# The node work between two graph layers placed in the last 98 units of the first layer

## The diff under test

The stage `middle` goes. Its work becomes a class `Nodes` whose steps (three blocks each, 33 steps) are spread over the last units of the first layer: step j begins at unit 786 + 3j, and its parts follow with lags of up to 21 units, so that the last parts come after the last unit. Both are in one block of the program, without a barrier between them. The last 136 units are written out instead of looped. Rows of x for the first 24 steps are loaded and biased from unit 744 on, in memory that the buffers of the edge codes had. To make room in PSUM, the score, weight and sum tiles of a unit have one bank each instead of two, for all 880 units; the waits that go with them ask for the unit before instead of the one two before. Normalization and the bfloat16 parts of q are made by ScalarE instead of VectorE, a block's 512 results are taken from PSUM in one instruction instead of three, the skip product and its residual come from one weight matrix (identity added), and the stores are issued by SyncE instead of GpSimd.

```diff
-    def __init__(self, nc, st, a, edge_codes):
+    def __init__(self, nc, buffers, st, a, edge_codes):
...
-        self.rows = st.sb("h_rows", [P, EDGE_ROWS, self.n], BF16)
+        self.rows = buffers.sb("h_rows", [P, EDGE_ROWS, self.n], BF16)
...
+def store_unit(nc, sp, k, u, j, agg):
+    blk = sp.value_load(k.ureg[0:1, j, 1:2], min_val=0, max_val=BLOCKS - 1)
+    store_sums(nc, sp, u, j, j % RING, blk, agg)
...
+class Nodes:
...
+    def load_sums(self, eng, j):
+        if j >= self.aggs:
+            eng.wait_ge(self.y_done, j - self.aggs + 1)
+            gate(eng, self.sp_passed)
+        eng.dma_start(self.agg[:, j % self.aggs, :, :, :].rearrange("p b h c -> p b (h c)"), step_rows(self.agg0, j)).then_inc(self.agg_in[j % self.aggs], 16)
+    def store_rows(self, eng, j):
+        o = j % NBLK
+        eng.wait_ge(self.rows_done, NBLK * (j + 1))
+        gate(eng, self.sp_passed)
+        eng.dma_start(step_rows(self.kv_table, j), self.rows[:, o, :, D:3 * D]).then_inc(self.stored_n[o], 16)
+        eng.dma_start(step_rows(self.node1, j), self.rows[:, o, :, 3 * D:]).then_inc(self.stored_n[o], 16)
...
+    def attention(self, dve, j):
+        att = self.agg[:, j % self.aggs, :, :, 0:C]
+        dve.wait_ge(self.rec_done, j + 1)
+        self.nc.vector.tensor_tensor(att, att, self.rec[:, :, :].unsqueeze(3).to_broadcast([P, NBLK, H, C]), ALU.mult).then_inc(self.att_done, 1)
...
+    def finish_rows(self, dve, j, b):
+        o = j % NBLK
+        if b == 0 and j >= NBLK:
+            dve.wait_ge(self.stored_n[o], laps(j - NBLK, o, NBLK, 32))
+        dve.wait_ge(self.w_mm, NBLK * j + b + 1)
+        self.nc.vector.tensor_tensor(self.rows[:, o, b, 0:4 * D], self.p_w[j % self.sets][b][:, :], self.k.bcat1[:, :], ALU.add).then_inc(self.rows_done, 1)
+    def subtract(self, dve, j, i):
+        left = self.left[:, j % 2, :, :]
+        value = self.rows[:, j % NBLK, :, 0:D] if i == 0 else left
+        if i == 0 and j >= 2:
+            dve.wait_ge(self.part_done[PARTS - 1], j - 1)
+        dve.wait_ge(self.part_done[i], j + 1)
+        self.nc.vector.tensor_tensor(left, value, self.qparts[:, j % NBLK, :, i, :], ALU.subtract).then_inc(self.left_done[i], 1)
+    def deviations(self, act, j):
+        if j > 0:
+            act.wait_ge(self.rstd_done, j)
+        act.wait_ge(self.mv_done, j + 1)
+        self.nc.scalar.activation(self.std[:, :], self.mv[:, j % 2, :, 1], ACT.Sqrt, bias=self.k.eps[:, 0:1]).then_inc(self.std_done, 1)
+    def normalize(self, act, j):
+        i, o = j % 2, j % NBLK
+        if j >= NBLK:
+            act.wait_ge(self.stored_n[o], laps(j - NBLK, o, NBLK, 32))
+        act.wait_ge(self.shift_done, j + 1)
+        for b in range(NBLK):
+            last = self.nc.scalar.activation(self.rows[:, o, b, 4 * D:], self.x[:, j % self.xs, b, :], ACT.Identity,
+                                             bias=self.shift[:, i, b:b + 1], scale=self.rstd[:, i, b:b + 1])
+        last.then_inc(self.x1_done, 1)
+    def copy_turned(self, act, j):
+        if j >= self.turns:
+            act.wait_ge(self.w_mm, NBLK * (j - self.turns + 1))
+        act.wait_ge(self.t_mm, j + 1)
+        self.nc.scalar.copy(self.x1t[:, j % self.turns, :, :], self.p_t[:, :, :]).then_inc(self.x1t_done, 1)
+    def part(self, act, j, i):
+        o = j % NBLK
+        if i == 0:
+            if j >= NBLK:
+                act.wait_ge(self.stored_q[o], laps(j - NBLK, o, NBLK, 16))
+            act.wait_ge(self.rows_done, NBLK * (j + 1))
+            value = self.rows[:, o, :, 0:D]
+        else:
+            act.wait_ge(self.left_done[i - 1], j + 1)
+            value = self.left[:, j % 2, :, :]
+        self.nc.scalar.copy(self.qparts[:, o, :, i, :], value).then_inc(self.part_done[i], 1)
+    def turn(self, pe, j):
+        pe.wait_ge(self.x1_done, j + 1)
+        if j > 0:
+            pe.wait_ge(self.x1t_done, j)
+        for b in range(NBLK):
+            last = self.nc.tensor.transpose(self.p_t[:, b, :], self.rows[:, j % NBLK, b, 4 * D:], self.k.ident[:, :])
+        last.then_inc(self.t_mm, 1)
+    def product(self, pe, j, b):
+        if b == 0:
+            pe.wait_ge(self.x1t_done, j + 1)
+        if j == 0 and b == 0:
+            pe.wait_ge(self.scaled, 3)
+        if j >= self.sets:
+            pe.wait_ge(self.rows_done, NBLK * (j - self.sets) + b + 1)
+        self.nc.tensor.matmul(self.p_w[j % self.sets][b][:, :], self.x1t[:, j % self.turns, b, :], self.k.wcat1[:, :], start=True, stop=True).then_inc(self.w_mm, 1)
+TAIL = UNITS - 136
+FIRST = GROUPS - 1 + NBLK - 1 + 3
+X_STEPS = 24
+X_LATE = 9 - NBLK * X_STEPS + NBLK * 5
+def due(t, lag):
+    j, r = divmod(t - FIRST - lag, NBLK)
+    return j if r == 0 and 0 <= j < BLOCKS // NBLK else None
+def until_tail(eng, lead, step):
+    for s in range(-lead, RING):
+        step(s, s % RING)
+    with eng.Fori(RING, TAIL - RING + 1, RING) as base:
+        for p in range(RING):
+            step(base + p, p)
+def gat_layer(nc, st, k, a, table0, tgt0, agg0, edge_codes, neg_rows, kv_table, q_table, node1):
-    layer_buffers(nc, st, u, "g", 2)
+    layer_buffers(nc, st, u, "g", 1)
...
-    p_tgt = [st.ps(f"g_p_tgt{i}", [P, TILES, H]) for i in range(2)]
-    p_w = [st.ps(f"g_p_w{i}", [P, TILES, H]) for i in range(2)]
+    p_tgt, p_w = st.ps("g_p_tgt", [P, TILES, H]), st.ps("g_p_w", [P, TILES, H])
...
-    codes = EdgeCodes(nc, st, a, edge_codes)
-    flags = RunFlags(nc, st, a, codes, neg_rows)
+    with ExitStack() as c:
+        codes_st = Store(nc, c, st.whole)
+        codes = EdgeCodes(nc, codes_st, st, a, edge_codes)
+        flags = RunFlags(nc, codes_st, st, a, codes, neg_rows)
+    n = Nodes(nc, st, k, a, agg0, kv_table, q_table, node1, X_STEPS, 1, 1, 1)
+    codes_gone = st.sem("h_gone")
...
-            over_ring(sp, UNITS, RING, step)
-            store_last_sums(nc, sp, k, u, agg0)
+            until_tail(sp, 0, step)
+            for t in range(TAIL - RING + 1, FIRST + UNITS - GROUPS + 22):
+                if t + RING - 1 < UNITS:
+                    step(t + RING - 1, (t - 1) % RING)
+                elif t - 1 < UNITS:
+                    store_unit(nc, sp, k, u, t - 1, agg0)
+                j = t - TAIL
+                if j == 0:
+                    sp.wait_ge(codes_gone, 1)
+                if 0 <= j < X_STEPS:
+                    n.load_x(sp, j)
+                j = due(t, -2)
+                if j is not None:
+                    sp.wait_ge(u.stored[(t - 1) % RING], laps(t - 1, (t - 1) % RING, RING, 16))
+                    n.load_sums(sp, j)
+                j = due(t, X_LATE)
+                if j is not None and j >= X_STEPS:
+                    n.load_x(sp, j)
+                j = due(t, 13)
+                if j is not None:
+                    n.store_rows(sp, j)
+                j = due(t, 21)
+                if j is not None:
+                    n.store_q(sp, j)
+            for p in range(RING):
+                sp.wait_ge(u.stored[p], laps(UNITS - RING + p, p, RING, 16))
+            n.wait_stored(sp)
...
-                    nc.vector.tensor_tensor(score[:, q, :].rearrange("p (t h) -> p t h", h=H), here, p_tgt[q % 2][:, :, :], ALU.add).then_inc(score_done, 1)
+                    nc.vector.tensor_tensor(score[:, q, :].rearrange("p (t h) -> p t h", h=H), here, p_tgt[:, :, :], ALU.add).then_inc(score_done, 1)
...
-                        scalar=u.unit[:, q, 1:2], in1=u.p_sum[q % 2][:, :, :].rearrange("p h c -> p (h c)"),
+                        scalar=u.unit[:, q, 1:2], in1=u.p_sum[0][:, :, :].rearrange("p h c -> p (h c)"),
...
-                        p_w[p % 2][:, :, :].unsqueeze(3).to_broadcast([P, TILES, H, HC]), ALU.mult).then_inc(u.wgt_done, 1)
+                        p_w[:, :, :].unsqueeze(3).to_broadcast([P, TILES, H, HC]), ALU.mult).then_inc(u.wgt_done, 1)
...
+            until_tail(dve, 3, step)
+            n.weights(dve)
+            for t in range(TAIL, FIRST + UNITS - GROUPS + 20):
+                if t <= UNITS:
+                    step(t, t % RING)
+                if 0 <= t - TAIL - 2 < X_STEPS:
+                    n.add_bias(dve, t - TAIL - 2)
+                first, third = due(t, 0), due(t, 12)
+                if first is not None:
+                    n.denominators(dve, first)
+                if third is not None:
+                    n.finish_rows(dve, third, 2)
+                if first is not None:
+                    n.reciprocals(dve, first)
+                j = due(t, 15)
+                if j is not None:
+                    n.subtract(dve, j, 0)
+                if first is not None:
+                    n.attention(dve, first)
+                first, third = due(t, 1), due(t, 10)
+                if first is not None:
+                    n.residual(dve, first)
+                if third is not None:
+                    n.finish_rows(dve, third, 0)
+                if first is not None:
+                    n.statistics(dve, first)
+                j = due(t, 19)
+                if j is not None:
```

(180 more changed lines are left out.)

111 lines of the change are left out of this document (1 added, 110 removed).

## The program it belongs to

```python
# layer 0: per edge a softmax weight over the edges of its target, 8 heads of 16
exp_scores = exp(leaky_relu(src_scores[src] + tgt_scores[tgt], 0.2))
denom = segment_sum(exp_scores, tgt)
out = segment_sum(emb[src] * exp_scores[:, :, None] / (denom[tgt] + EPS), tgt) + bias
x = layernorm(x + out)                       # the node work begins here
# layer 1 needs of every node
q, k, v = x @ Wq + bq, x @ Wk + bk, x @ Wv + bv
skip = x @ Wskip + bskip
# and gathers k[src], v[src] for its edges
```

## The kernel as it stood

| | |
|---|---|
| median of 3 runs | 8898.0 us (8897.6 to 8899.66) |
| the profiled execution's own time | 8899.66 us |
| its span in the profile | 8898.0 us |
| mean granted TensorE clock | 0.746 |
| busy: TensorE, VectorE, ScalarE, GpSimd | 80%, 70%, 45%, 68% |
| last instruction of the first layer / first of the node stage | 4129.75 us / 4137.77 us |
| first and last start of a 128x512 product of the node stage | 4147.5 us / 4477.0 us |
| first matmul of the edge layer | 4503.3 us |

### One profiled run, no edit

One profiled execution on the slowest core, in us unless ns is written; L12 is line 12 of the kernel. 1 busy time (PEld: TensorE's weight loads), 2 busy tenths in 40 slices (PEclk: granted clock), 3 DMA queues, 4 the chain that ended last, 5 costly groups with the idle time before them and its releaser, 6 DMA issues. The chain is left out here.

```text
span 8898.0 us, 299165 instructions
## 1 busy us (share of the span) xinstructions
PE 7089.5 (80%) x77340; PEld 5927.0 (67%) x77340; DVE 6271.2 (70%) x22084; ACT 3982.9 (45%) x11797; POOL 6091.7 (68%) x6608
## 2 busy tenths in 40 slices
PE   2666666666677777776679999999999999999966
PEld 2555555555666666664257777888888888888854
DVE  4444444444444444456978888999999999999977
ACT  0322222333333333332045555666666666666644
POOL 1777777777777777774267777777777777777600
PEclk6555555555555555555689999999999999999988
DMA  6333333333333333334455566666666666666622
GB/s 161 77 75 75 76 75 75 76 76 76 76 77 77 77 77 78 78 78 99 145 159 167 171 171 170 173 173 174 175 175 177 177 178 178 177 179 177 169 67 60
DMA packets 1242172, 1101.28 MB, mean 124 GB/s; under 512 B 542070, under 2 KB 1080198, under 8 KB 1241468
## 3 DMA queue, kind: packets, MB, share of 16 engines
q0 software_dynamic: 263024, 684.84, 28.2%
q1 hardware_dynamic: 910334, 391.91, 16.4%
q10 hardware_dynamic: 68750, 23.83, 1.1%
HBM read 916.07 MB, written 183.64 MB: 124 GB/s over the span
## 5 line engine op out<-in xcount | busy, mean ns | idle before, releaser
L587 POOL DMA_INDIRECT g_rows<-table,g_index x3136 | 2975.7, 949 | 1001.8 <-issue 882.9
L587 POOL DMA_INDIRECT e_rows<-kv_table,e_index x3136 | 2972.0, 948 | 957.3 <-issue 923.0
L674 PE MATMUL g_p_sum<-g_wgt,g_hot_f 128*128 128x136 f32 x7040 | 1918.8, 454 | 106.6 <-DVE g_wgt L760 22.5
L674 PEld LDWEIGHTS g_p_sum<-g_wgt,g_hot_f 128*128 128x128 f32 x7040 | 1637.3, 330 | 337.2 <-DVE g_wgt L760 275.3
L647 ACT CAST g_hot_f<-g_hot 128x512 f32<-128x512 bf16 x880 | 543.9, 618 | 2616.1 <-DVE g_hot L638 2613.6
L655 PE MATMUL g_p_hot<-k_ident_b,g_hot 128*128 128x128 bf16 x3520 | 534.9, 307 | 1198.7 <-DVE g_hot L638 1197.9
L655 PEld LDWEIGHTS g_p_hot<-k_ident_b,g_hot 128*128 128x128 bf16 x3520 | 302.7, 130 | 1273.2 <-DVE g_hot L638 1272.3
L735 DVE TENSOR_TENSOR g_score<-g_rows,g_p_tgt 128x32 f32<-128x32 f32 x880 | 163.5, 186 | 1260.8 <-POOLq L81 894.0
L1254 PE MATMUL e_p_sum<-e_wgt,e_hot_f 128*128 128x136 f32 x7040 | 1013.1, 287 | 2.3 <-DVE e_wgt L1184 2.3
L743 DVE SCALAR_TENSOR_TENSOR g_acc<-g_acc,g_unit,g_p_sum 128x136 f32<-128x136 f32 x880 | 312.5, 355 | 851.5 <-PE g_p_sum L674 821.5
L1254 PEld LDWEIGHTS e_p_sum<-e_wgt,e_hot_f 128*128 128x128 f32 x7040 | 881.8, 191 | 2.6 <-issue 2.6
(11 more groups left out here) (201 smaller groups left out, 14618.1 us busy)
## 6 DMA issues: line engine op xcount, KB each, us to landing
e_attr<-in_attr_t SPq DMA_DIRECT2D x880, 128.0 KB
e_qblk<-q_table SPq DMA_DIRECT2D x880, 96.0 KB
agg<-g_acc SPq DMA_DIRECT2D x880, 68.0 KB
agg<-e_acc SPq DMA_DIRECT2D x880, 68.0 KB
g_rows<-table,g_index POOLq DMA_INDIRECT x3136
e_rows<-kv_table,e_index POOLq DMA_INDIRECT x3136
g_cols<-in_dst_cols SPq DMA_DIRECT2D x880, 2.0 KB
g_tblk<-tgt SPq DMA_DIRECT2D x880, 6.0 KB
```

What stands on the lines that cost most here:

```text
L587: nc.gpsimd.indirect_dma_start(out=self.rows[:, (slot + 1) % RING, t, :], out_offset=None, in_=self.table, in_offset=bass.IndirectOffsetOn ...
L674: last = nc.tensor.matmul(u.p_sum[p % banks][:, :, :].rearrange("p h c -> p (h c)"), u.hot_f[:, p, t, :], u.wgt[:, p, t, :, :].rearrange(" ...
```

## A guess before measuring

VectorE was taken to bound the node stage, GpSimd's gathers the last first-layer units, and TensorE those units once merged. 8898 - 349 (stage) + 73 (tail) + 30 (drain) = 8652, stated as 8660 us; range 8590 to 8745.

## Timing with the edit

Change in run time: -3.0%.

| | before | after |
|---|---|---|
| median | 8897.8 us (4 runs) | 8628.28 us (8623.09 to 8640.58, 4 runs) |
| the profiled execution's own time, its span | 8899.66, 8898.0 us | 8629.06, 8627.4 us |
| ratio of the times | | 0.9699, 95% interval 0.9684 to 0.9714 |
| last sum of the last unit starts | 4129.8 us | 4177.0 us |
| first gather of the edge layer starts | 4498.5 us | 4229.3 us |

A forecast was written before the change was run, and what follows sets the result against it.

The forecast's parts named there:

- The stage is removed, 349 us: Node stage between the layers: removing it and one barrier takes 349 us off, from 4131 to about 4480 us.
- The units have room for the node work, because the gathers set their pace and VectorE stands idle half the time: Last 98 first-layer units: GpSimd's gathers, 1.25 us each, fill nearly the 398 us; VectorE stands idle 173.7 us.
- The clock of TensorE rises once the node work's matmuls join: Last 98 units: clock, 0.50 there and 0.66 in the node stage, rises further once TensorE is nearly always busy.
- The last units take 4.8 us each because TensorE's work does not fit, 73 us in all: Last 98 units: TensorE needs 5.4 us a unit at clock 0.50, near 4.8 with it risen; tail grows about 73 us.
- VectorE keeps 2.1 us a block, 4.1 us a unit: Merged units: 2.1 of 3.1 us node work a block stay on VectorE; with 2.0 of its own, 4.1 a unit.
- ScalarE's table loads fit: Merged units: ScalarE gets two table loads of 1283 ns per three blocks, which fit.
- The drain, 30 us: Behind the last unit: the last steps of the node work drain, adding some 30 us.
- The halved PSUM banks cost nothing: All 880 units: new waits from single banks fall on work already done in order, so they were given nothing.
- The way to a slower kernel that the prediction named: 744 earlier units: single banks stretch each by 0.35 us, adding 260 us, time 8920 us; slower by over 0.2% 0.04.

## Looking back

### Why the prediction was right, and the step in it that was not

The main cause of the 269.5 us: the node work no longer stands alone between the layers. Before, 368.7 us passed from the last unit of the first layer to the first gather of the edge layer; after, 52.3 us, and the units themselves end 47.2 us later. The change had two parts to it. With the node work put behind the last unit again, but in its new form, the kernel took 8783.7 us, ratio 0.9869 to the kernel before: rewritten instructions and one barrier less give 112 us of it by the profiles, 119 us by the medians (6.46 us a step of three blocks instead of 10.4). The overlap gives the other 157 us.

- **The stage is removed, 349 us: right.** Its last instruction had stood 355 us behind the last unit. The prediction did not ask how much of that the new form would have saved without any overlap; it was two fifths of the result.
- **The units have room for the node work, because the gathers set their pace and VectorE stands idle half the time: right in the main.** VectorE's idle time behind the sum products was 173.7 us in the last 98 units; 1.6 us of it were left in the last 82. The gathers and the short gaps ahead of them still filled GpSimd's time (253.1 and 76.3 of 330 us from 3800 us on).
- **The clock of TensorE rises once the node work's matmuls join: right, but not for the reason given.** It was granted at 0.50 in these units before and at 0.81 after, that is, at 2.4 GHz for over half the time instead of at 1.2 GHz throughout. The sum product fell from 454 to 334 ns. The prediction expected this once TensorE is nearly always busy; it was busy 294.67 of 398 us, no more than before (299.50), and with the wide products in bfloat16 the clock was still 0.76.
- **The last units take 4.8 us each because TensorE's work does not fit, 73 us in all: this step failed, in its size and its cause.** They grew by 47 us, and TensorE was busy 3.4 us a unit of 4.6 (units 801 to 860). A part of the excess is a reading: the records of the wide product overlap, so the 1051 ns of one stand for 0.88 us of busy time (174.6 us for 198). That 73 and 47 are of one order is luck, since the growth came from elsewhere. With the wide products in bfloat16 the last unit ended at 4181.5 us against 4177.0 us. With 34 us less work on VectorE (its two subtractions a step left out) it ended at 4179.0 us. Neither sets the pace. What did for the larger part is the order of SyncE's program: it issues the load of the sums and the stores of the results between the transfers of the units, waits for landings one after the other, and falls two units behind (a sum's store goes out 8.7 us after the sum is made, before the node work 0.3 us), and VectorE (52.2 us) and ScalarE (64.0 us) wait for transfers that went out late. With the load alone issued earlier, VectorE's wait vanished, ScalarE's grew to 82.2 us and the time stayed (8636.2 us). With the stores issued by ScalarE, the same bytes on another queue, the time fell to 8599.67 us (ratio 0.9666, interval 0.9649 to 0.9682, against 0.9684 to 0.9714 of the changed kernel). With the load issued earlier and the stores on ScalarE, the last unit ended at 4146.3 us: 31 of the 47 us went with the late transfers.
- **The rest, 16 us, lies with the gathers.** GpSimd took 1002 ns for one in the last units instead of 946. With the load issued earlier and the stores on ScalarE a gather still took 993 ns, gathers and gaps filled 328.8 of 330 us, and the last gather started 19.1 us later than before.
- **VectorE keeps 2.1 us a block, 4.1 us a unit: somewhat too much.** In units 801 to 860 it was busy 3.7 us a unit, 1.8 us of it with node work.
- **ScalarE's table loads fit: right.** They took 1283 ns each, twice a step, and with the stores on ScalarE, and all table loads still in place, the last unit ended 14.5 us earlier. The Trainium skill, page "ScalarE: Activation LUTs", section "What ACT_TABLE_LOAD costs", gives the same 1283 ns and a drain of 1380 ns on top; in the trace the load at 3956.04 us is followed by the square root at 3957.34 us, so only the load was paid.
- **The drain, 30 us: too small.** 38.5 us passed from the end of the last sum to the last instruction (4215.8 us), at about 6.9 us for a step, with the lags of up to 21 units run through step by step.
- **The halved PSUM banks cost nothing: right.** The same 740 units were done by 3560 us in both kernels, and with the node work behind the loop the last unit started its sum at 4130.5 us against 4129.8 us. The way to a slower kernel that the prediction named was not there.

The sum, 8652 us, thus came out 24 us too high: 26 us too many for the last units and 6 too few for the stage, against some 9 too few for the drain. It was rounded up to 8660.

### What to carry to other kernels

A stage that one engine bounds can go into the shadow of a loop that another engine bounds, and what it still costs is read from who waits in the merged loop, not from the busy shares: here four engines were between 66% and 78% busy, and of them only GpSimd, at 77%, had no time left, since the gaps between its gathers filled the rest. The other limit was SyncE, which no busy share shows. When work is merged, look at the engine that issues the transfers in program order and waits for landings between them: moving three issues in thirteen to another engine was worth 29 us by the medians, a smaller wide product on TensorE 5 us and a tenth less work on VectorE nothing. Measure the rewritten stage alone as well, since a rewrite and an overlap in one change are easily both booked as overlap.

### What the runs showed of the hardware

TensorE stayed at 1.2 GHz (granted 0.50) from 230 to 3570 us of the first layer though it was 67 to 75% busy there. With the node work's transposes and one wide float32 product a unit added, and a busy share no higher, 294.67 of 398 us, the granted clock was 0.81. With the product in bfloat16 it still was 0.76. So a busy share alone did not tell the clock, and extra TensorE work made the work already there cheaper: the sum product went from 454 to 334 ns.

A gather issued by GpSimd, 944 ns at the median, took 1099 ns on average and up to 1.38 us where it overlapped node work on VectorE with two SBUF inputs (3800 to 4130 us); in the kernel before none took over 1.04 us there. In a loop that such gathers pace, VectorE's work is not free even where VectorE is idle a fifth of the time.
